# A graph-attention layer with a two-of-sixteen expert feed-forward: when list 2's pads are written, and where four scatters stand on GpSimd

### What does this kernel compute?

```
x = x + attention(layernorm(x), adj)       # Wh = h W^T; leaky-relu scores masked by adj; softmax; probs @ Wh
x = x + experts(layernorm(x))              # gate: softmax over 16 experts, the best two, renormalised
                                           # experts: sum over the two of gate * (silu(h w1[e]) * (h w2[e])) @ w3[e]
```

### What was edited?

Two edits. In SP's program the 16 transfers that write the pads of table 1 go from behind list 1's loop to right behind the weights of quad 3, ahead of the wait for `dispatched_b`. (The two deleted lines at that place loaded weights for quads 4 to 3, that is for none.) In GpSimd's table a new entry puts four dispatches, tiles 32 to 35, between root 14 and root 15; before, all 32 late ones stood behind root 15.

```diff
             load_up(3, 1)
-            for q in range(4, NQA):
-                load_up(q, q % 2)
+            for b in range(NE // QT):
+                clear_pads(1, b * QT, pad_in[1])
             sp.wait_ge(table_ready, 2)
             sp.wait_ge(dispatched_b, 16 * (NG - GG * FIRST[EARLY]))
...
             for q in (NQ, NQ + 1):
                 load_up(q, q % 2)
-            for b in range(NE // QT):
-                clear_pads(1, b * QT, pad_in[1])
             sp.wait_ge(pad_in[1], 16 * NE)
...
-            DISPATCHED = {8: 4, 9: 4, 10: 4, 11: 6, 12: 6, 13: 5, 14: 3}
+            DISPATCHED = {8: 4, 9: 4, 10: 4, 11: 6, 12: 6, 13: 5, 14: 3, 16: 4}
```

### Where does the old version spend its time?

How to read it: one execution, slowest core, us unless ns; L and a number is a source line. 1 busy time by engine, 2 the same in 40 slices (tenths; PEclk the granted TensorE clock), 3 DMA queues, 4 the chain that set the end, 5 groups by cost and what they waited for, 6 DMA issues and landing times.

```text
span 455.6 us, 11418 instructions
## 1 busy us (share of the span) xinstructions
PE 372.8 (82%) x2965; PEld 347.3 (76%) x2966; DVE 259.4 (57%) x997; ACT 224.3 (49%) x564; POOL 259.4 (57%) x283
## 2 busy tenths in 40 slices
PE   2779879877866868952999999994399999999991
PEld 1558758656755757852999999994299999999991
DVE  2599999998787766730444444442044444444451
ACT  1358856575652644430545555552055555555540
POOL 5123124856872147777777666666037665776663
PEclk9999999999877876995999999998589999999996
DMA  3254325544654514946998877846667676676610
GB/s 99 81 162 133 113 81 147 180 141 151 194 189 165 152 37 151 274 172 206 312 297 280 261 257 257 274 169 202 173 192 223 213 237 216 209 232 219 227 35 0
DMA packets 75546, 83.34 MB, mean 183 GB/s; under 512 B 10564, under 2 KB 60111, under 8 KB 75504
## 3 DMA queue, kind: packets, MB, share of 16 engines
q1 hardware_dynamic: 66032, 61.58, 44.3%
q0 software_dynamic: 9472, 21.26, 13.3%
HBM read 36.06 MB, written 28.94 MB: 143 GB/s over the span
## 4 chain that ended last, share of the span: by engine, by line
PE 47%; DVE 18%; issue 13%; POOL 8%; DMA 5%; SPq 4%; ACT 3%; POOLq 0%; DVEq 0%; ACTq 0%
PE bank L487 23%; PE bank L497 11%; POOL out_dram L1027 6%; PE bank L364 5%; DVE h L678 3%; DVE stats L668 2%; DMA shared<-in_adj_dram 2%; ACT R L546 2%; DVE R L731 2%; PE bank L410 2%; PE bank L412 2%; POOL sorted_rows L1005 2%; SPq L296 1%; DVE shared L708 1%; PE bank L418 1%
## 5 line engine op out<-in xcount | busy, mean ns | idle before, releaser
L487 PE MATMUL bank<-xT,w_t 128*128 128x128 f32 x1280 | 173.8, 280 | 2.5 <-issue 1.0
L487 PEld LDWEIGHTS bank<-xT,w_t 128*128 128x128 f32 x1280 | 160.0, 197 | 3.7 <-issue 3.6
L927 DVE TENSOR_TENSOR prob<-em,bank 128x256 f32<-128x256 f32 x160 | 67.4, 421 | 134.1 <-ACT em L612 99.5
L612 ACT ACTIVATE em<-bank 128x256 f32<-128x256 f32 x160 | 61.3, 384 | 110.8 <-PE bank L487 106.3
L1027 POOL DMA_INDIRECT out_dram<-R x80 | 78.6, 982 | 54.5 <-issue 30.6
L497 PE MATMUL bank<-W,prob 128*128 x640 | 98.1, 277 | 2.4 <-DVE prob L927 1.3
L1027 POOL DMA_INDIRECT sorted_rows<-R x80 | 78.7, 984 | 31.6 <-issue 27.4
L497 PEld LDWEIGHTS bank<-W,prob 128*128 128x128 f32 x640 | 84.5, 193 | 3.0 <-issue 3.0
L996 POOL TENSOR_TENSOR rstd<-var_eps,half_neg 128x4 f32<-128x4 f32 x32 | 32.6, 1028 | 85.0 <-DVE var_eps L684 85.0
L1005 POOL DMA_INDIRECT sorted_rows<-R,ROW x64 | 64.7, 1012 | 18.4 <-issue 17.5
L364 PE MATMUL bank<-ident,R 128*128 128x128 f32 x224 | 37.9, 296 | 44.0 <-DMA R<-sorted_rows 25.5
(11 more groups left out here) (124 smaller groups left out, 371.5 us busy)
## 6 DMA issues: line engine op xcount, KB each, us to landing
R<-sorted_rows SPq DMA_DIRECT2D x160, 130.0 KB
w_t<-W SPq DMA_DIRECT2D x80, 256.0 KB, 2.4
W<-in_L_ffn_w_dram SPq DMA_DIRECT2D x48, 128.0 KB, 3.1
sorted_rows<-pad SPq DMA_DIRECT2D x34, 130.0 KB, 2.3
R<-in_x_dram SPq DMA_DIRECT2D x16, 256.0 KB, 3.0
shared<-in_adj_dram SPq DMA_DIRECT2D x16, 256.0 KB, 3.8
sorted_rows<-R POOLq DMA_INDIRECT x80
out_dram<-R POOLq DMA_INDIRECT x80
```

The source lines that it names most:

```text
L487: ins = nc.tensor.matmul(H[k][:, m * P:(m + 1) * P], w_t[:, par, k, m * P:(m + 1) * P], xT[:, par, k * P:(k + 1) * P], start=True, stop=True)
L612: nc.scalar.activation(sil[:, k % 2, :], H[k][:, 0:HC * P], ACT.Silu).then_inc(silu_ready, 1)
L927: V.tensor_tensor(hidT[:, k, :], sil[:, k % 2, :], H[k][:, HC * P:2 * HC * P], ALU.mult).then_inc(hid_ready, 1)
```

### How fast was the old version?

| | us |
|---|---|
| median of three runs | 456.99 (456.24 to 458.05) |
| the profiled execution | 457.38 |
| its span, first to last instruction | 455.6 |
| PE busy in the span | 372.8 (82%) |
| DVE busy | 259.4 (57%) |
| POOL busy | 259.4 (57%) |
| ACT busy | 224.3 (49%) |
| mean granted TensorE clock, share of full | 0.921 |

### What was expected?

PE's two pauses, 13.2 us before list 1's quad 4 and 12.3 between the lists, were taken as the bound. Savings of 1.9 + 2.67 = 4.6 us bring the median of 456.99 to 452.4 us, range 450.3 to 455.1.

### What happened to the run time?

The edit saved 0.93% of the run time.

The changed kernel takes 453.53 us (median of six runs, 452.55 to 455.60), the kernel before 458.27 over its six runs: a ratio of 0.9907, interval 0.9878 to 0.9937, or 4.3 us less. (The ratio compares the runs themselves, not the two medians, which lie 4.7 us apart.) The forecast was 4.6 us less, 452.4 us counted from the median of 456.99 that the kernel before had over its first three runs. The profiled execution of the changed kernel has a span of 450.8 us, against 455.6.

The account below looks back on a forecast made before the run.

Parts of the forecast that it names:

- Four dispatches between the roots: In GpSimd's 5.54 us hole before root 15, four dispatches take 4.84 us; the last dispatch starts 5.06 us earlier.
- SP ends last: Before quad 4, SP's pads end at 206.05, after the last dispatch lands; of 5.06 us only 2.1 are left.
- What SP's pads cost: Behind quad 3's weights: 0.52 us to the first pad, 10.72 of issue, 5.46 to PE; list 1 starts 1.9 earlier.
- The second count, by bytes and engines: Before quad 4, DMA engines drain pads and dispatches by 207.6, then quad 4's loads; PE starts at 211.6.
- The pads gone from between the lists: In PE's second pause the last send ends the wait, landing after 2.46 us; list 2 starts 2.67 us earlier.
- The clock, taken as nothing: After both shortened pauses PE still restarts at 1.2 GHz, the slow restart costs the same: no change.
- The sum: Over both pauses, 1.9 + 2.67 = 4.6 us less, giving 452.4 us on the median's footing.
- A: Both pauses: pads issue in 9.40 us and the last send lands in 1.8; 6.7 us less, 450.3; chance 0.12.
- B: Before quad 4, engines drain at 261 GB/s; list 1 starts 2.7 us later, 457.0, no change; chance 0.09.
- C: Between the lists, the last send lands shortly before 321.1, so the middle gives 0.1 us; 455.0; chance 0.07.
- E: SP's queue is full at the second pads, 1.38 us each; PE starts 10.9 later; 465.2; chance 0.06.
- D: Slow dispatches end root 15 1.9 us late; list 1's start gains nothing, the middle 2.67; 454.3; chance 0.05.

Follow-up runs that it names:

- the second time: The changed kernel with no edit, timed and traced again: ratio 0.9870 to the kernel before, 5.9 us faster.
- the run with one-row pads: Against the kernel with only the dispatches moved: 16 one-row (1 KB) transfers added behind quad 3's weights, whole pads still between the lists; ratio 0.9905 to the kernel before.
- the run with eight dispatches: Against the kernel with only the dispatches moved: eight dispatches in place of four between the last two roots; ratio 0.9868 to the kernel before.
- eight dispatches and the pads spread: Against the kernel before: eight dispatches between the last two roots, table 1's pads four behind quad 13, four behind quad 19, eight between the lists; ratio 0.9859.
- the pads spread: Against the changed kernel: table 1's pads four behind quad 13, four behind quad 19, eight between the lists; ratio 0.9799 to the kernel before.

### Why was the prediction right, point by point?

**Four dispatches between the roots: right.** They start at 158.21 and the fourth ends at 163.15, 4.94 us where 4.84 was taken, and root 15 waits 0.45 us for DVE behind them (0.5 forecast). GpSimd ends 5.1 us earlier (5.06). Alone they bring quad 4 forward by 4.8. The Trainium skill's page "SBUF — State Buffer", section "SBUF: two separate sides", says that GpSimd can't write the descriptors of its transfers while VectorE runs an operation that locks the port pair they share. Whether DVE's operations here lock it, no run shows; DVE was busy for 4.62 of the 5.00 us from 158.20, and the first of the four took 1.14 us (1.04 behind root 15 before) and the others 0.96, so the trace shows next to nothing of it in this place.

**SP ends last: right, and the main point.** There is no wait on line 322 in the changed kernel; take eight pads away and it is back. PE's first pause shrank from 13.2 us to 12.3 and 11.8 only, where 11.3 was forecast, because SP ended later than taken.

**What SP's pads cost: mis-sized.** This is the term that was off. I took 0.52 us from the weights to the first pad and 10.72 of issue. Measured are 194.33 - 193.38 = 0.95 and 11.27 (0.96 and 11.10 the second time). The 0.52 was the step from a wait to a load; here the first step is a read of the pads' addresses, which alone took 0.73. The 10.72 was one execution of a time that scatters: the first set took 10.44 to 11.37 us in the eleven traces. Of the 0.55 more nearly all lies at one pad, whose issue took 1.38 us behind a pause of 0.37 (1.22 behind 0.37 the second time), where the longest issue of the set I took has 1.19. The other three reads of addresses add up to much the same, 1.70 us against 1.66. From SP's release to PE it is 5.80 (5.42 the second time) where 5.46 was taken. So the start of list 1 gains 0.9 to 1.4 us, not 1.9. The second count, by bytes and engines, agreed with the first to 0.1 us, but it isn't what binds: the run with one-row pads shows that SP's time is the bound. Nor did quad 4's loads wait behind the pads on SP's queue: the last landed 3.32 us after its issue, and 3.21 before.

**The pads gone from between the lists: right.** 3.0 and 2.9 us measured, 2.67 forecast: the last send lands in 2.13 us in place of the 2.46 that was taken from a dispatch. Why it is shorter no run shows; there were no pads beside that dispatch either.

**The clock, taken as nothing: not quite.** Quad 4 took 7.72 and 8.02 us against 7.32 before, because the full clock came back later. The rest of list 1 made up for it in the first trace (100.03 against 100.00), not in the second (100.50).

**The sum.** 0.9 + 3.0 = 3.9 against 4.6 (1.4 + 2.9 = 4.3 by the second trace, 3.8 with its longer list 1); timed 4.3 us (2.9 to 5.6) and 5.9 (4.3 to 7.5). The forecast was 1 us too large in one term and 0.3 too small in the other. That a timed difference lies closer to 4.6 than the stages do is luck: the times scatter by more than that.

**The rivals.** A (all of it better), B (the engines drain at 261 GB/s), C (sends late) and E (each pad held up) did not happen. What comes later beside the pads is the dispatch's landing (3.66 and 3.90 in place of 2.46), and in the changed kernel SP ends after it. D's root was never late. What a late one costs in the changed kernel wasn't run; the rows of the run with eight dispatches speak for D's price, since SP ends last there and its pads wait for what follows root 15.

### What carries over to other kernels?

When work goes into an engine's idle time, compare its length with the idle time that is left *after* everything else in the change has shortened it: SP's 13.3 us of idle time were enough for the pads (10.8 us alone, 11.3 with both edits) until the dispatches ended 5 us earlier, and then they weren't. A block of many small transfers can be cut, and its parts put where each fits: half here and half there lost 0.7 us in place of 3.9. An engine that is late for something which then waits for a third engine costs nothing, so price a delay at the wait that ends last, not where it arises, and do it again in the kernel with all edits: the same late root is free where GpSimd ends last and not where SP does. One trace gives one draw: a row that is taken as a price should be read in more than one execution.

### What did the runs show that I had not expected?

- Issuing costs SP 332 ns for a transfer of 128 rows and still 224 ns for one of a single row; with its steps a pad takes about 0.52 us. In table 0's set the longest issue took 0.8 to 1.9 us in all runs, in table 1's set at the new place 1.38 and 1.22 in the changed kernel's two traces, and 0.34 in the run with the pads alone.
- The last dispatch, 133 KB, lands 2.46 to 2.73 us after its start in six runs, but 3.66 and 3.90 in the two with SP's pads beside it.
- The granted clock of PE after the first pause. With a pause of 3.06 us PE returned at 2.4 GHz (first row below, eight dispatches), with one of 3.62 as well (eight dispatches and the pads spread), with one of 8.47 at 1.2 GHz (second row, dispatches alone). When 2.4 GHz came back after the restart differed from run to run: before some 3 us, in the changed kernel 4 and 4.6, with the pads alone and the pads spread 5, in the run with one-row pads 6. That is up to 1.5 us of list 1 that no edit explains.

```profile
209.18:211.18 2.00, 2.00 (x18) 2.00 (x19) 0.35 (x1) 0.60 (x1) 1.70 (x2) 1.00 1.05 331
```

```profile
207.49:209.49 2.00, 2.00 (x10) 2.00 (x11) 0.00 (x0) 0.60 (x1) 1.47 (x2) 0.50 0.88 297
```

- The full clock at the restart didn't shorten list 1 with eight dispatches (100.05 against 99.98): quad 5's rows then came 0.75 us late. With eight dispatches and the pads spread list 1 was 0.9 shorter.
- The front part, the same in all these kernels, scatters by 6 us up to root 14. That is more than the change moves, and it is why stages were read, and why times could not rank the best versions.
